# All pairs of fields in uniform jobs of eight pairs, each with its own moving fields

**Trace summary.** How to read it: one execution, slowest core, us unless ns; L and a number is a source line. 1 busy time by engine, 2 the same in 40 slices (tenths; PEclk the granted TensorE clock), 3 DMA queues, 4 the chain that set the end, 5 groups by cost and what they waited for, 6 DMA issues and landing times.

```text
span 569.6 us, 21569 instructions
## 1 busy us (share of the span) xinstructions
PE 560.3 (98%) x10144; PEld 197.4 (35%) x10144; DVE 533.2 (94%) x467; ACT 43.2 (8%) x49; POOL 453.2 (80%) x154
## 2 busy tenths in 40 slices
PE   7999999999999999999999999999999999999996
PEld 1323433433343333333333333333333343333331
DVE  3998899999999999999999999999999999999995
ACT  1101100000000000001000100000000000001000
POOL 1999999859777888788887779597777977779594
PEclk9999999999999999999999999999999999999999
DMA  8977485745853755749999656576585575675621
GB/s 271 405 238 193 113 212 106 197 108 167 204 121 87 192 155 110 185 107 295 339 339 294 187 131 167 120 164 154 104 241 118 118 185 129 168 182 121 181 61 53
DMA packets 38489, 99.97 MB, mean 176 GB/s; under 512 B 3968, under 2 KB 21376, under 8 KB 33792
## 3 DMA queue, kind: packets, MB, share of 16 engines
q0 software_dynamic: 5184, 37.75, 33.6%
q1 hardware_dynamic: 30768, 56.37, 29.7%
q10 hardware_dynamic: 2448, 4.46, 2.1%
HBM read 56.10 MB, written 4.72 MB: 107 GB/s over the span
## 4 chain that ended last, share of the span: by engine, by line
PE 90%; DVE 4%; DMA 3%; POOL 1%; issue 1%; SPq 1%; ACT 0%; ACTq 0%; POOLq 0%; DVEq 0%
PE tps L376 69%; PE rps L444 19%; DVE prod L487 3%; PE tps L384 2%; DMA prod<-prod 2%; DMA xs<-x_t 1%; POOL prod L363 1%; POOL prod L349 0%; SPq L283 0%; ACT sums L307 0%; ACT prod L317 0%; SPq L282 0%; SPq L260 0%; ACTq L309 0%; DVE sums L492 0%
## 5 line engine op out<-in xcount | busy, mean ns | idle before, releaser
L487 DVE TENSOR_TENSOR prod<-tps,mult 128x1024 f32<-128x1024 f32 x433 | 495.6, 1218 | 27.9 <-PE tps L376 26.8
L376 PE MATMUL tps<-xs,weights 64*32 64x512 f32 x7680 | 455.1, 591 | 3.2 <-DMA xs<-x_t 2.2
L363 POOL TENSOR_TENSOR prod<-prod 128x2048 f32<-128x2048 f32 x76 | 348.6, 4601 | 86.9 <-DVE prod L487 84.7
L376 PEld LDWEIGHTS tps<-xs,weights 64*32 64x32 f32 x7680 | 147.2, 106 | 282.9 <-DVE prod L487 137.2
L444 PE MATMUL rps<-prod,ones_quad 64*32 64x512 f32 x1792 | 123.1, 589 | 0.8 <-DMA prod<-prod 0.8
L349 POOL TENSOR_TENSOR prod<-prod,mult 128x1024 f32<-128x1024 f32 x31 | 76.3, 2463 | 5.3 <-ACT prod L317 5.3
L317 ACT ACTIVATE prod<-tps 128x1024 f32<-128x1024 f32 x31 | 31.8, 1025 | 434.9 <-PE tps L376 434.9
L444 PEld LDWEIGHTS rps<-prod,ones_quad 64*32 64x32 f32 x1792 | 37.9, 107 | 59.4 <-issue 54.7
L361 POOL DMA_DIRECT2D prod<-prod x36 | 31.5, 875 | 15.7 <-DVE prod L487 11.8
L487 DVE TENSOR_TENSOR prod<-tps,xs 128x1024 f32<-128x1024 f32 x32 | 37.6, 1219 | 3.2 <-PE tps L376 3.0
L444 PE MATMUL rps<-prod,ones_pair 64*32 64x512 f32 x384 | 27.2, 590 | 0.0
(11 more groups left out here) (6 smaller groups left out, 0.7 us busy)
## 6 DMA issues: line engine op xcount, KB each, us to landing
prod<-prod POOLq DMA_DIRECT2D x36, 1024.0 KB, 9.1
mult<-x_multipliers SPq DMA_DIRECT2D x21, 1024.0 KB, 6.9
xs<-x_t SPq DMA_DIRECT2D x31, 512.0 KB, 13.0
weights<-w_t SPq DMA_DIRECT2D x112, 128.0 KB, 5.6
sums_t<-sums ACTq DMA_DIRECT2D x17, 256.0 KB, 3.3
weights<-w_t SPq DMA_DIRECT2D x24, 64.0 KB, 5.3
mult<-x_multipliers SPq DMA_DIRECT2D x4, 256.0 KB, 5.9
xs<-x_t SPq DMA_DIRECT2D x2, 256.0 KB, 4.7
```

Of the source, the lines that this page charges most:

```text
L363: nc.gpsimd.tensor_tensor(total, total, other, ALU.add).then_inc(added, 1)
L376: last = nc.tensor.matmul(tps[32 * q:32 * q + 32, buf, row, :], weights[E * row:E * row + E, slot, at:at + 32], x_part(row, k, c), start=T ...
L487: nc.vector.tensor_tensor(into, tps[:, i % TBUF], multiplier(m, h, c), ALU.mult).then_inc(prod_ready, 1)
```

**Timings so far.**

| | before |
|---|---|
| median of 3 runs | 569.1 us (568.92 to 569.4) |
| the profiled execution, its own time | 571.38 us |
| its span, from the first to the last instruction | 569.6 us |
| busy: TensorE, VectorE, GpSimd, ScalarE | 560.3, 533.2, 453.2, 43.2 us |
| mean granted TensorE clock | 1.00 |
| DMA moved | 99.97 MB, of these 37.75 MB by the queue of the additions |

**Reference program.**

```python
row, col = np.triu_indices(32, k=1)        # 496 pairs
p = x[:, row]                              # x: (2048, 32, 64)
q = x[:, col]
out = jnp.einsum('bni,oni,bno->bn', p, kernel, q)   # kernel: (64, 496, 64)
```

**Modification.** All 496 pairs now go in 62 jobs of eight pairs, each in four chunks; a job is a group g of four multiplier fields and eight moving fields. Most jobs keep one tile as moving data; thirteen "mixed" jobs, listed in a table, take each of the eight moving fields from a tile of their own, so that the pairs inside a group are covered too. For them one more x tile is loaded, with fields 5 and 4 in the other order. The number of halves goes from 136 to 124; the order of the jobs changes. A plan string gives for each half who adds (`g` GpSimd, `d` DMA, `u` nobody: `prod0` and `prod1` are both summed by TensorE) and, by an upper-case letter, that GpSimd multiplies one chunk. In it are 41 `g`, 24 `G`, 32 `d`, 24 `D`, 2 `U` and 1 `u`. The multiplier buffers go from 3 to 2, and the lead of the loads from 8 to 12 halves; the lag of the first sums is shorter. The diff, cut to its core:

```diff
--- before.py
+++ after.py
@@ -10,16 +10,16 @@
 PAIRS = FIELDS * (FIELDS - 1) // 2
 HB = BATCH // 2
 CH = 512
-XT = FIELDS // 2
+XT = FIELDS // 2 + 1
 TBUF = 3
 P0BUF = 9
 P1BUF = 5
 WBUF = 8
-MBUF = 3
+MBUF = 2
 PLACES = 16
-SKIPPED = 8
+SKIPPED = 4
 SUM_LAG = 6
-LEAD = 8
+LEAD = 12
 WLEAD = 6
 SCRATCH = 8192
...
+TURNED = (5, 4)
+
+
+MIXED = {
+    (7, 2): (4, 30, 4, 28, 29, 5, 31, 5),
+    (7, 9): (30, 18, 18, 18, 19, 31, 19, 19),
+    (7, 11): (22, 22, 5, 22, 23, 4, 23, 23),
+    (7, 13): (5, 26, 26, 26, 27, 27, 27, 4),
+    (6, 12): (26, 26, 28, 24, 25, 27, 27, 31),
+    (5, 10): (22, 22, 30, 20, 21, 23, 23, 29),
+    (4, 8): (18, 18, 28, 16, 17, 19, 19, 29),
+    (3, 1): (14, 2, 2, 2, 3, 3, 3, 4),
+    (3, 5): (5, 10, 10, 10, 11, 5, 11, 11),
+    (3, 6): (4, 14, 5, 12, 13, 4, 15, 13),
+    (2, 4): (10, 10, 12, 8, 9, 11, 11, 13),
+    (1, 2): (14, 6, 4, 4, 5, 15, 7, 5),
+    (0, 0): (2, 2, 12, 0, 1, 3, 3, 15),
+}
+
+
+FIRST_GROUP = ((0, 1, 3, 4, 5, 6, 7, 8, 10, 12, 11, 13, 9, 2), (12, 10, 8, 9, 11, 13, 7, 6, 5, 4, 3, 2, 1, 0))
+OTHER_GROUPS = ((6, (12, 11, 10, 9, 8, 7, 6, 5, 4, 3, 2, 1, 0)), (5, (10, 9, 8, 7, 6, 5, 4, 3, 2, 1, 0)),
+                (4, (8, 7, 6, 5, 4, 3, 2, 1, 0)), (3, (6, 5, 1, 4, 3, 0)), (2, (4, 3, 2)), (1, (2, 1, 0)),
+                (0, (0, 5, 4)))
+
+
+def moving_fields(job):
+    g, k = job
+    return MIXED.get(job, (2 * k,) * 4 + (2 * k + 1,) * 4)
+
+
+def tile_of(row, field):
+    return XT - 1 if field == TURNED[row] else field // 2
 
 
 def jobs_in_order(b):
-
-    quads = [("quad", g, k) for g in range(FIELDS // 4 - 1, 0, -1)
-             for k in (range(2 * g) if b == 0 else range(2 * g - 1, -1, -1))]
-    spread = len(PLAIN) if b == 0 else len(PLAIN) - 1
-    out = []
-    for n, job in enumerate(quads, 1):
-        out.append(job)
-        out += [PLAIN[i] for i in range(len(PLAIN)) if min((i + 1) * len(quads) // spread, len(quads)) == n]
-    return out
+    return [(7, k) for k in FIRST_GROUP[b]] + [(g, k) for g, ks in OTHER_GROUPS for k in ks]
...
+QUARTERS = [(0, 0), (0, 1), (1, 0), (1, 1)]
+CHUNKS = [(m, h, c) for m in range(NH) for h, c in QUARTERS]
 
 
 def chunks_before(m):
-    return sum(len(chunks_of(p)) for p in range(m))
-
-
-def quads_before(m):
-    return sum(q < m for q in QUADS)
-
-
-
-DMA_ADDS = {m for n, m in enumerate(QUADS) if n >= 4 and n % 3 == 1}
-GPSIMD_MULTIPLIES = {m for n, m in enumerate(QUADS) if n and (n % 4 == 0 or n in (1, 2, 7, 10))}
+    return 4 * m
+
+
+
+
+PLAN = ("UUGdGdgDgDggDgDgdGdGdgGdGdgDgDggDgDgdGdGddGdGdgDgDggDgDgdGdGdd"
+        "GdGdgDgDggDgDgdGdGdgGdGdgDgDggDgDgdGdGdgGdGdgDgDggDgDgdGdGdggu")
+DMA_ADDS = {m for m in range(NH) if PLAN[m] in "dD"}
+UNADDED = {m for m in range(NH) if PLAN[m] in "uU"}
 
 
 def by_gpsimd(m, h, c):
 
-    return (h, c) == (0, 0) and m in GPSIMD_MULTIPLIES
+
+    return (h, c) == ((0, 0) if m else (0, 1)) and PLAN[m].isupper()
...
+FIRST_LAGS = (1, 1, 2, 3, 4, 5)
+
+
 def lag_of(m):
-
-    return min(SUM_LAG, m + 2, max(1, (NH - 1 - m) // 2 + 1))
+    lag = FIRST_LAGS[m] if m < len(FIRST_LAGS) else SUM_LAG
+    return min(lag, max(1, (NH - 1 - m) // 2 + 1))
...
-            job, b = HALVES[m]
             part = slice(c * CH, c * CH + CH)
-            if job[0] == "pair":
-                return xs[:, 2 * job[1] + 1, part].unsqueeze(1).to_broadcast([128, 2, CH])
-            slot = multiplier_of(m) % MBUF
-            if job[0] == "quad":
-                return mult[:, slot, h, part].unsqueeze(1).to_broadcast([128, 2, CH])
-            return mult[:, slot, :, part]
+            return mult[:, multiplier_of(m) % MBUF, h, part].unsqueeze(1).to_broadcast([128, 2, CH])
...
-                if job[0] == "quad":
+                if m not in UNADDED:
 
                     end = chunks_before(m + 1)
                     pool.wait_ge(prod_ready, dve_before(end))
                     if gpsimd_before(end) > gpsimd_before(end - 4):
                         pool.wait_ge(multiplied, gpsimd_before(end))
-                    buf = quads_before(m) % P1BUF
+                    buf = m % P1BUF
                     total = into.rearrange("p c a n -> p (c a n)")
                     other = prod1[:, buf].rearrange("p c a n -> p (c a n)")
                     if m in DMA_ADDS:
...
-            def full_chunk(slot, k, h, c, buf):
-
+            def chunk(job, slot, h, c, buf):
+
+                fields = moving_fields(job)
                 for row in range(2):
                     for q in range(4):
                         at = 128 * h + 32 * q
                         last = nc.tensor.matmul(tps[32 * q:32 * q + 32, buf, row, :],
                                                 weights[E * row:E * row + E, slot, at:at + 32],
-                                                x_part(row, k, c), start=True, stop=True)
+                                                x_part(row, tile_of(row, fields[4 * row + q]), c), start=True, stop=True)
                 return last
...
-                    if (h, c) == (1, 0) and quads_before(m) >= P1BUF:
-
-                        wait_for_add(QUADS[quads_before(m) - P1BUF])
-                    if job[0] == "diag":
-                        last = diag_chunk(slot, job[1], c, i % TBUF)
-                    else:
-                        last = full_chunk(slot, movers[0], h, c, i % TBUF)
+                    if (h, c) == (1, 0) and m >= P1BUF and m - P1BUF not in UNADDED:
+
+
+                        wait_for_add(m - P1BUF)
+                    last = chunk(job, slot, h, c, i % TBUF)
                     last.then_inc(t_ready, 1)
...
             def sum_half(m):
-                job, _ = HALVES[m]
                 group, place = place_of(m)
                 first = m == 0 or place == 0
                 if first and group:
 
                     for row in range(2):
                         pe.wait_ge(sums_copied[row], group)
-                if job[0] == "quad":
+                summed_products = [prod0[:, m % P0BUF]]
+                if m in UNADDED:
+
+                    pe.wait_ge(prod_ready, dve_before(chunks_before(m + 1)))
+                    if gpsimd_before(chunks_before(m + 1)):
+                        pe.wait_ge(multiplied, gpsimd_before(chunks_before(m + 1)))
+                    summed_products.append(prod1[:, m % P1BUF])
+                else:
                     wait_for_add(m)
-                    ones = ones_quad
-                else:
-                    end = chunks_before(m + 1)
-                    pe.wait_ge(prod_ready, dve_before(end))
-                    if gpsimd_before(end) > gpsimd_before(end - 2):
-                        pe.wait_ge(multiplied, gpsimd_before(end))
-                    ones = ones_pair
                 end = place == PLACES - 1 or m == NH - 1
-                for row in range(2):
-                    for q in range(4):
-                        last = nc.tensor.matmul(rps[32 * q:32 * q + 32, row, :],
-                                                ones[E * row:E * row + E, 30 - 2 * place:62 - 2 * place],
-                                                prod0[E * row:E * row + E, m % P0BUF, q // 2, q % 2, :],
-                                                start=first, stop=end)
+                for n, products in enumerate(summed_products, 1):
+                    for row in range(2):
+                        for q in range(4):
+                            last = nc.tensor.matmul(rps[32 * q:32 * q + 32, row, :],
+                                                    ones_quad[E * row:E * row + E, 30 - 2 * place:62 - 2 * place],
+                                                    products[E * row:E * row + E, q // 2, q % 2, :],
+                                                    start=first and n == 1, stop=end and n == len(summed_products))
                 last.then_inc(half_summed, 1)
```

More of the change, by code:

```diff
@@ L63, in summed_through @@
     return min(PLACES * (group + 1) - SKIPPED, NH)
[L67 to L76, removed]
-def chunks_before(m):
-    return sum(len(chunks_of(p)) for p in range(m))
-def quads_before(m):
-    return sum(q < m for q in QUADS)
-DMA_ADDS = {m for n, m in enumerate(QUADS) if n >= 4 and n % 3 == 1}
-GPSIMD_MULTIPLIES = {m for n, m in enumerate(QUADS) if n and (n % 4 == 0 or n in (1, 2, 7, 10))}
+QUARTERS = [(0, 0), (0, 1), (1, 0), (1, 1)]
+CHUNKS = [(m, h, c) for m in range(NH) for h, c in QUARTERS]
+def chunks_before(m):
+    return 4 * m
[3 more added lines that the diff above has]
+UNADDED = {m for m in range(NH) if PLAN[m] in "uU"}
 def by_gpsimd(m, h, c):
-    return (h, c) == (0, 0) and m in GPSIMD_MULTIPLIES
+    return (h, c) == ((0, 0) if m else (0, 1)) and PLAN[m].isupper()
 def gpsimd_before(i):
@@ L106, in gpsimd_adds_before, with tiles_of, halves_with_tile @@
 def gpsimd_adds_before(m):
-    return sum(q < m and q not in DMA_ADDS for q in QUADS)
+    return sum(PLAN[q] in "gG" for q in range(m))
 def dma_adds_before(m, buf):
-    return sum(q < m and q in DMA_ADDS and n % P1BUF == buf for n, q in enumerate(QUADS))
-def movers_of(job):
```

(143 more changed lines are left out.)

3 lines of the change are left out of this document (removed).

**Effect.** Change in run time: +2.7%.

| | before | after |
|---|---|---|
| median | 569.18 us (568.92 to 569.4, 4 runs) | 584.88 us (583.84 to 585.64, 4 runs) |
| ratio, 95% interval | | 1.0267 [1.0243, 1.0291] |
| span of the profiled execution | 569.6 us | 583.8 us |
| busy: TensorE, VectorE | 560.3, 533.2 us | 556.6, 513.7 us |
| DMA moved; by the queue of the additions | 99.97 MB; 37.75 MB | 115.15 MB; 58.72 MB |

A forecast was written before the change was run, and what follows sets the result against it. The prediction took TensorE, busy 98% of the span, to set the pace nearly everywhere. From 569.1 us it took 7.7 us for nine groups and 2.5 us of stalls: 558.9 us, 8 times in 10 between 555.0 and 565.0 us.

The forecast's parts named there:

- Nine groups of matmuls fewer: On TensorE's path: 127 groups of sums instead of 136, at 0.857 us each, saving 7.7 us.
- The DMA engines as no limit: DMA queues: additions' share rises from 33.6% to about 53%, about 82% with loads; no time added to the sum.
- The way to the other side: TensorE's second products: DMA additions land in over 15 us, costing 12 us over 124 halves; 571 us; slower given 0.08.
- 2.5 us back from VectorE's lighter load: TensorE's waits behind VectorE: about 22 us less VectorE work removes part of the thin stalls, 2.5 us.
- thin stalls: TensorE's small waits behind VectorE, spread over the kernel before; counted as about 13 us.
- The start as before: Start of the kernel: cost estimated unchanged, as sums fill waits but more additions by DMA run there.

**Why the prediction was wrong.**

The main cause of the 15.7 us: at the crossing from the first to the second half of the batch the multipliers of group 0 came 14.8 us too late. TensorE stood still for 13.1 us, its granted clock fell to 0.50, and the stall of the stretch from 255 to 300 us rose from 0.5 to 15.4 us. Three parts of the change make it together. With two multiplier buffers instead of three, that 1 MB load can be issued only when the products of half 55 are done, 13 us ahead of its use (a half is here one job on one half of the batch). With 56 additions by DMA instead of 36, the additions hold 72% of the DMA engines just there, where they held 34% before, while x is loaded again. And the longer lead puts seven tiles of x ahead of the load, which takes 27.7 us.

The stall of a stretch is here its length less 0.857 us for every 16 matmul records of TensorE in it. Each part taken back alone gives about half of the time back, so they are not independent; the whole change has a ratio to before of 1.0267:

- With three buffers alone the kernel took 578.4 us (1.0133). The load was issued at 245.39 us and landed in 6.8 us; the stall was 9.9 us, now for late weights.
- With the lead of 8 alone it took 577.0 us (1.0111), the load took 17.8 us and the stall was 7.7 us.
- With six halves there added by GpSimd instead, two buffers and the lead of 12, it took 577.3 us (1.0128), the load took 18.2 us and the stall was 7.3 us.

With three buffers, eight such halves and three chunks moved off ScalarE's stores it took 567.0 us, 0.9942 [0.9915, 0.9969] of before, and the stall was 1.3 us. With the plan of those eight halves left as it was, the same kernel had 1.0073 and 9.9 us. Between these two stand the additions by DMA in the eight halves, and three more products on VectorE: a 1 MB load issued at 255 to 256 us landed in 27.6 us with the additions and in 12.6 us without. The x tile that the change adds and its order of jobs are still in the kernel of 567.0 us, so by themselves they don't make the stall of the crossing.

Point by point:

- **Nine groups of matmuls fewer, 7.7 us on TensorE's path: right in count.** The records fell from 10144 to 10000, nine groups of 16. The saving shows only when the stalls are away: the kernel of 567.0 us has a span 5.2 us under that of before, with 2.3 us more stalls over the whole span, which makes 7.5 us.
- **The DMA engines as no limit: the step that failed.** The prediction worked out that the additions' share would rise to 53% and the whole to 82%, and put nothing for it in the sum. The shares were good (50.9% for the additions, 26.0% for the loads), the reading was not: they are averages over the span, and in the stretch where x is loaded again the engines were already at 1.03 before. Loads got 58.0% of them from 255 to 270 us before, 31.7% after. The term put at nothing measured 14.9 us, the growth of the stall from 255 to 300 us, together with the buffer and the lead; the additions by themselves, with three buffers, made 8.6 us of stall there (9.9 us against 1.3 us). The page of the kernel before showed it: in its row of 40 slices (tenths of the DMA engines' time) the 19th to the 22nd, 256 to 313 us, are full.

```profile
DMA  8977485745853755749999656576585575675621
```

- **The way to the other side: right engine, wrong victim.** The prediction's strongest rival had additions by DMA land in over 15 us, and TensorE wait for second products, evenly over the halves, 571 us in all. They landed in 9.5 us as a median. The loads were the ones that slowed (multipliers from 6.9 to 12.0 us as a median, and 27.7 us for one), and the time was lost in one place.
- **Two multiplier buffers and the longer lead: not priced at all.** The diff shows `MBUF` going from 3 to 2, and the groups 2, 1 and 0 have three halves each, so a freed buffer is needed again 13 us later (3 x 4.3 us). That is enough for a landing of 6.9 us, the median of the kernel before, and not for 27.7 us; it would not quite have been enough for one of the two multiplier loads of the kernel before near 255 us, which took 13.8 us.
- **2.5 us back from VectorE's lighter load: did not come.** VectorE's busy time fell by 20 us as forecast, yet the stalls spread thin from 60 to 255 and from 300 to 540 us rose from 9.2 to 13.0 us, and were 9.9 us in the kernel of 567.0 us. There was also less to win than the prediction had it: it counted about 13 us of thin stalls before. One part may be that ScalarE's copies for a store stood ahead of a chunk for TensorE in three places instead of one. With three buffers alone the two long stretches had 13.8 us, with the three chunks moved as well 7.3 us; but the medians differ by 3.8 us and the intervals of their ratios overlap, so this is likely and not shown. Why the smaller total of VectorE gives nothing more was not tested. An explanation that fits the rows, and was not tested either: a half with all four chunks on VectorE costs it 4 x 1.144 = 4.6 us (8 products take 9.15 us in the chain of the kernel before) against 4.3 us on TensorE, whatever the total is.
- **The start as before: nearly.** It cost 2.7 us more. Taking the first two additions by DMA away won two groups in the first 60 us, but nothing at the end.

The Trainium skill, page "DMA: Bandwidth & Descriptors", section "SWDGE vs HWDGE vs iDMA", states that inside each DMA engine the software path of GpSimd (SWDGE) and the hardware path (HWDGE) feed different queues, and that the engine goes round-robin between them. The trace agrees in kind: cut into five stretches of 3 us, the time from 255 to 270 us has both queues at work in each, the additions with 44.5% to 81.4% of the engines and the loads with 19.9% to 58.6%. The trace adds that the turns are not equal in time: in those 15 us the additions had 304 packets and 71.7% of the time, the loads 663 packets and 31.7%.

**What to carry to other kernels.**

Work that is moved to the DMA engines should be priced in the stretch where they are full already, and by what the loads beside it lose, not by the average over the span or by its own landing time. A change that removes a buffer sets a deadline (here three halves, 13 us) that has to be held against the longest landing in that stretch, not the median. Loads issued earlier are paid for by those behind them: a lead of 12 put seven tiles of x ahead of the one load with a deadline, and it took 27.7 us where it took 17.8 us with the lead of 8. And a stretch of a chain of waits is not a gap on the engine that waits at its end: 3.1 us in the chain through ScalarE were 0.6 to 0.9 us of idle time on TensorE. When nine groups less on the limiting engine don't show, a ledger of its stalls by stretch tells where they went.

**What the runs showed of the hardware.**

- An addition by DMA is dear: 50.9% of 583.8 us for 56 additions is 5.3 us of all sixteen DMA engines for each, or 5.1 us for each MB by the 58.72 MB of its queue, while the loads took 26.0% for 51.13 MB, 3.0 us for each MB. GpSimd's own addition takes 4.59 us of GpSimd and nothing of the DMA engines.
- The same kind of load has very different times within 10 us: with three buffers the 1 MB issued at 245.39 us landed in 6.8 us, and the 1 MB issued at 255.38 us, in the reload of x, in 27.6 us.
- A stall on TensorE costs more than its length: behind the gap of 13.1 us the first four groups took 5.81 us instead of 3.43 us at a granted clock that had been at 0.50 from 280 to 290 us.
- Freed DMA time goes to the loads at once: with the additions of six halves away the loads moved 5.38 MB from 270 to 285 us, against 2.27 MB.
